# A four-part network of sixteen sequences: last stage unrolled and reordered, scalar work moved to GpSimd, unread matmuls on TensorE

## What was changed

Stage C is written out for all steps with new lists. The chain of small per-token scalars between the quantisations is partly moved to GpSimd and shortened by folding constants; the ternary weights are made by GpSimd before its stage C. The softmax division is one instruction per sequence with a broadcast factor. TensorE runs matmuls whose results nobody reads (`keep_clock`) at eight points: ahead of stage A, around both whole-tensor maxima and after the first FFN of stage C.

```diff
 ROUND = 1.5 * 2.0 ** 23
+LIMIT = SCALE_MIN / QMAX
 BONUS_MAX = 54.0
...
-            most = max(lag for lag, _ in work if lag is not None)
-            def step(t, lags, first=False):
+            for t in range(PAIRS + max(lag for lag, _ in work)):
                 for lag, do in work:
-                    if lag in lags:
+                    if lag == at_step(t):
+                        do()
+                    elif lag >= 0 and 0 <= t - lag < PAIRS:
                         do(t - lag)
-                    elif lag is None and first:
-                        do()
-            for t in range(most):
-                step(t, range(t + 1), t == 0)
-            with engine.Fori(most, PAIRS) as t:
-                step(t, range(most + 1))
-            for t in range(PAIRS, PAIRS + most):
-                step(t, range(t - PAIRS + 1, most + 1))
         def seq(t, n):
...
             pool.wait_ge(x2b_ready, SEQS)
+            def ternary(i, weights):
+                part = raw_tern[:, i * HID1:(i + 1) * HID1]
+                nc.gpsimd.tensor_scalar(part, part, tern_i[:, i:i + 1], 1.0, ALU.mult, ALU.min).then_inc(tern_scaled, 1)
+                pool.wait_ge(tern_scaled, i + 1)
+                nc.gpsimd.tensor_scalar(part, part, -1.0, ROUND, ALU.max, ALU.add).then_inc(tern_rounded, 1)
+                pool.wait_ge(tern_rounded, i + 1)
+                nc.gpsimd.tensor_scalar(weights, part, ROUND, None, ALU.subtract).then_inc(tern_ready, 1)
+            pool.wait_ge(gain2_ready, 1)
+            ternary(0, upT[:, :, :].rearrange("p c o -> p (c o)"))
+            ternary(1, downT[:, :, :].rearrange("p c o -> p (c o)"))
             def c_residual(g):
...
             def c_x4_rstd(g):
-                pool.wait_ge(g1_begun, g + 1)
-                nc.gpsimd.tensor_tensor(pair_cols(g1, g), pair_cols(g1_base, g), minus_half[:, 0:PAIR], ALU.pow).then_inc(g1_ready, 1)
+                pool.wait_ge(ssq_ready, (g + 1) * PAIR)
+                nc.gpsimd.tensor_scalar(pair_cols(base1, g), pair_cols(ssq, g), LIMIT ** 2, LIMIT ** 2 * LN_EPS * DIM, ALU.mult,
+                                        ALU.add).then_inc(base1_ready, 1)
+                pool.wait_ge(base1_ready, g + 1)
+                nc.gpsimd.tensor_tensor(pair_cols(g1, g), pair_cols(base1, g), minus_half[:, 0:PAIR], ALU.pow).then_inc(g1_ready, 1)
+                pool.wait_ge(g1_ready, g + 1)
+                nc.gpsimd.tensor_tensor(pair_cols(lim1, g), pair_cols(base1, g), pair_cols(g1, g), ALU.mult).then_inc(lim1_ready, 1)
+            def c_gain_rq(g):
+                pool.wait_ge(q1_ready, g + 1)
+                nc.gpsimd.tensor_tensor(pair_cols(e1, g), pair_cols(q1, g), pair_cols(g1, g), ALU.mult).then_inc(e1_ready, 1)
+                pool.wait_ge(e1_ready, g + 1)
+                nc.gpsimd.tensor_tensor(pair_cols(e1_sq, g), pair_cols(e1, g), pair_cols(e1, g), ALU.mult).then_inc(e1_squared, 1)
+                pool.wait_ge(e1_squared, g + 1)
+                nc.gpsimd.tensor_scalar(pair_cols(g2, g), pair_cols(e1_sq, g), gain2_lim[:, 0:1], None, ALU.mult).then_inc(g2_ready, 1)
             def c_fly1(g):
...
             pool.sem_inc(fly1_ready, PAIR)
-            stage_c(pool, (3, c_fly2), (0, c_residual), (2, c_x4_rstd), (0, c_x3_rstd), (1, c_fold), (2, c_fly1))
+            stage_c(pool, (2, c_fold), (3, c_fly1), (3, c_fly2), (0, c_residual), (2, c_x4_rstd), (0, c_x3_rstd), (2, c_gain_rq))
         @block.scalar
...
                     act.wait_ge(had1_ready, n + 1)
-                    nc.scalar.activation(x4T[s], up_bank(s, DIM), ACT.Square, accum_out=ssq[:, ds(n, 1)]).then_inc(ssq_ready, 1)
+                    nc.scalar.activation(x4T[s], up_bank(s, DIM), ACT.Square, scale=1.0 / math.sqrt(DIM), accum_out=ssq[:, ds(n, 1)]).then_inc(ssq_ready, 1)
             def c_round_xq(g):
...
             act.wait_ge(s2x_ready, 1)
-            stage_c(act, (3, c_squares), (2, c_prob), (0, c_hidden), (3, c_round_xq), (3, c_turn_xq), (3, c_relu), (1, c_query),
-                    (4, c_round_rq), (1, c_exp), (2, c_turn_x4), (4, c_turn_rq))
+            stage_c(act, (3, c_prob), (0, c_hidden), (4, c_round_xq), (4, c_turn_xq), (2, c_query), (4, c_relu), (5, c_round_rq), (2, c_exp),
+                    (3, c_turn_x4), (5, c_turn_rq), (3, c_squares))
         @block.vector
         def _(dve):
...
             dve.sem_inc(y_ready, PAIR)
-            nc.vector.memset(ones[:, :], 1.0)
+            nc.vector.memset(ones[:, :], 1.0).then_inc(ones_ready, 1)
             nc.vector.memset(zeros[:, :], 0.0)
...
                 link(nc.vector.reciprocal(tern_i[:, :], tern[:, :]))
+                link(nc.vector.scalar_tensor_tensor(gain2[:, :], tern[:, 0:1], FWHT2 * LIMIT ** 2, tern[:, 0:1], ALU.mult, ALU.mult))
+                nc.vector.tensor_scalar(gain2_lim[:, :], gain2[:, :], 1.0 / LIMIT, None, ALU.mult).then_inc(gain2_ready, 1)
+                link(nc.vector.tensor_tensor(gain2_out[:, :], gain2[:, :], tern[:, 1:2], ALU.mult))
                 nc.vector.tensor_copy(s2_all[:, :], bank(7, DIM)).then_inc(s2_copied, 1)
...
             def c_x3_means(g):
                 means(x3_stat, x3_stats, x3_mv, x3_mean, g)
-            def ternary():
-                for i in range(2):
-                    part = raw_tern[:, i * HID1:(i + 1) * HID1]
-                    last = nc.vector.tensor_scalar(part, part, tern_i[:, i:i + 1], 1.0, ALU.mult, ALU.min)
-                link(last)
-                link(nc.vector.tensor_scalar(raw_tern[:, :], raw_tern[:, :], -1.0, ROUND, ALU.max, ALU.add))
-                nc.vector.tensor_scalar(upT[:, :, :].rearrange("p c o -> p (c o)"), raw_tern[:, 0:HID1], ROUND, None, ALU.subtract).then_inc(tern_ready, 1)
-                nc.vector.tensor_scalar(downT[:, :, :].rearrange("p c o -> p (c o)"), raw_tern[:, HID1:2 * HID1], ROUND, None,
-                                        ALU.subtract).then_inc(tern_ready, 1)
             def c_x3_norm(g):
...
             def c_softmax(g):
...
                     dve.wait_ge(inv_ready, n + 1)
-                    for c in range(KC):
-                        last = nc.vector.tensor_scalar(prob[s][:, c * DIM:(c + 1) * DIM], attn_bank(s, DIM, c * DIM),
-                                                       row_inv[:, s * KC + c:s * KC + c + 1], None, ALU.mult)
-                    last.then_inc(prob_ready, 1)
+                    nc.vector.tensor_tensor(prob[s].rearrange("p (c k) -> p c k", c=KC), attn_bank(s).rearrange("p (c k) -> p c k", c=KC),
+                                            row_inv[:, s * KC:(s + 1) * KC].unsqueeze(2).to_broadcast([P, KC, DIM]), ALU.mult).then_inc(prob_ready, 1)
             def c_x4(g):
...
-            def c_x4_base(g):
-                for s, n in pair_seqs(g):
-                    dve.wait_ge(ssq_ready, n + 1)
-                nc.vector.tensor_scalar(pair_cols(g1_base, g), pair_cols(ssq, g), 1.0 / DIM, LN_EPS * DIM, ALU.mult, ALU.add).then_inc(g1_begun, 1)
             def c_max_xq(g):
...
                     nc.vector.tensor_reduce(a1[:, ds(n, 1)], up_bank(s, DIM), AX.X, ALU.max, apply_absolute_value=True).then_inc(a1_ready, 1)
-            def c_limit_xq(g):
-                dve.wait_ge(g1_ready, g + 1)
-                nc.vector.scalar_tensor_tensor(pair_cols(lim1, g), pair_cols(g1_base, g), SCALE_MIN / QMAX, pair_cols(g1, g), ALU.mult, ALU.mult).then_inc(lim1_ready, 1)
             def c_unit_xq(g):
...
                 nc.vector.reciprocal(pair_cols(f1, g), pair_cols(q1, g)).then_inc(f1_ready, 1)
-            def c_worth_xq(g):
-                dve.wait_ge(q1_ready, g + 1)
-                nc.vector.scalar_tensor_tensor(pair_cols(d1, g), pair_cols(q1, g), tern[:, 0:1], pair_cols(g1, g), ALU.mult, ALU.mult).then_inc(d1_ready, 1)
-            def c_gain_rq(g):
-                dve.wait_ge(d1_ready, g + 1)
-                nc.vector.scalar_tensor_tensor(pair_cols(g2, g), pair_cols(d1, g), FWHT2, pair_cols(d1, g), ALU.mult, ALU.mult).then_inc(g2_ready, 1)
-            def c_gain_inv(g):
+            def c_limit_rq(g):
                 dve.wait_ge(g2_ready, g + 1)
-                nc.vector.reciprocal(pair_cols(i2, g), pair_cols(g2, g)).then_inc(i2_ready, 1)
-            def c_limit_rq(g):
-                dve.wait_ge(i2_ready, g + 1)
-                nc.vector.tensor_scalar(pair_cols(lim2, g), pair_cols(i2, g), SCALE_MIN / QMAX, None, ALU.mult).then_inc(lim2_ready, 1)
+                nc.vector.reciprocal(pair_cols(lim2, g), pair_cols(g2, g)).then_inc(lim2_ready, 1)
             def c_square(g):
...
             def c_worth_rq(g):
                 dve.wait_ge(q2_ready, g + 1)
-                nc.vector.scalar_tensor_tensor(pair_cols(d2, g), pair_cols(q2, g), tern[:, 1:2], pair_cols(g2, g), ALU.mult, ALU.mult).then_inc(d2_ready, 1)
+                nc.vector.scalar_tensor_tensor(pair_cols(d2, g), pair_cols(q2, g), gain2_out[:, 0:1], pair_cols(e1_sq, g), ALU.mult, ALU.mult).then_inc(d2_ready, 1)
             def c_out(g):
...
             dve.sem_inc(sq_ready, PAIR)
```

(39 more changed lines are left out.)

## The computation

```python
def act_quant(x, bits):                      # per token, 8 bits
    scale = qb / clip(max(abs(x), axis=-1), 1e-05)
    return clip(round(x * scale), -qb, qb) / scale
def weight_quant(w):                         # ternary, one scale per tensor
    scale = clip(mean(abs(w)), 1e-05)
    return clip(round(w / scale), -1, 1) * scale
def hbitlinear(x, w, bits):
    return einsum('bsh,oh->bso', act_quant(fwht(x), bits), weight_quant(w))

x = x + wkv(w, u, layernorm(x), ctx)                         # exponentially decayed sums over tokens
x = x + int8_linear(gelu(int8_linear(layernorm(x), w1, b1)), w2, b2)   # one scale for the whole tensor
x = x + attention(layernorm(x), ctx, QW, KW, VW)             # 256 x 256 scores of one sequence, softmax
h = hbitlinear(layernorm(x), w_up, 8)                        # 256 -> 512
x = x + hbitlinear(square(relu(h)), w_down, 8)               # 512 -> 256
```

## The kernel as it stood

| what | value |
|---|---|
| median of 3 runs | 279.13 us (278.72 to 281.45) |
| the profiled execution | 279.54 us, span 276.9 us |
| busy over the span | PE 205.7 (74%), DVE 209.0 (75%), ACT 181.1 (65%), POOL 134.8 (49%) us |
| chain that ended last | DVE 33%, PE 31%, ACT 12%, POOL 9%, issue 8%, DMA 4% |
| granted TensorE clock, mean of the run | 0.932 |
| granted clock, 86 to 92 us and 119 to 133 us | 0.50 and 0.67 |
| POOL x_all line 398, 128x512 f32, mean of 8 | 1910 ns |
| POOL idle before the first residual of stage C (126.51 us) | 18.24 us |
| DVE making the ternary weights (lines 837 to 841) | 131.31 to 135.31 us |
| one turn of the loop of stage C (DVE line 817, 190.89, 207.07, 223.25 us in the chain) | 16.18 us |

### Its profile

The page is one execution under the profiler, slowest core; times in us unless marked ns, Lnnn a source line. Parts: engine busy times, 40 slices in busy tenths (PEclk is TensorE's granted clock), DMA queues, the critical chain, the costliest instruction groups (busy, mean ns, idle before and its releaser), DMA issues.

```text
span 276.9 us, 4726 instructions
## 1 busy us (share of the span) xinstructions
PE 205.7 (74%) x1370; PEld 163.2 (59%) x1370; DVE 209.0 (75%) x491; ACT 181.1 (65%) x364; POOL 134.8 (49%) x224
## 2 busy tenths in 40 slices
PE   0858778888740899714979788899888889896665
PEld 0637767777630655113747567687777768685543
DVE  4199967888893689954978787989798998866541
ACT  2447466888534689983366868595977866867623
POOL 2105464555532096003045594948668394839360
PEclk9979979999995599967599999999999999999997
DMA  6993101110000000010010101020010201010111
GB/s 162 319 377 130 39 1 39 40 39 0 2 0 0 1 0 2 0 38 0 0 38 4 38 2 38 1 76 0 29 47 0 76 0 59 20 38 4 39 38 38
DMA packets 11893, 12.28 MB, mean 44 GB/s; under 512 B 1122, under 2 KB 11364, under 8 KB 11876
## 3 DMA queue, kind: packets, MB, share of 16 engines
q1 hardware_dynamic: 11152, 11.54, 12.6%
q10 hardware_dynamic: 724, 0.53, 0.9%
HBM read 7.87 MB, written 2.10 MB: 36 GB/s over the span
## 4 chain that ended last, share of the span: by engine, by line
DVE 33%; PE 31%; ACT 12%; POOL 9%; issue 8%; DMA 4%; SPq 1%; DVEq 1%; POOLq 0%; ACTq 0%
DVE h_max L801 7%; PE psum L1166 4%; ACT psum L573 4%; PE psum L1125 4%; DMA hid<-in_L_ffn_w 4%; DVE parts L730 3%; POOL x_all L398 3%; PE psum L997 3%; DVE entries L817 3%; PE psum L1141 3%; PE psum L1096 3%; PE psum L1117 2%; PE psum L1180 2%; ACT hid L562 2%; DVE parts L737 2%
## 5 line engine op out<-in xcount | busy, mean ns | idle before, releaser
L997 PE MATMUL psum<-diag_bonus,entries 128*128 128x128 f32 x128 | 24.3, 294 | 10.8 <-POOL states L391 10.8
L997 PEld LDWEIGHTS psum<-diag_bonus,entries 128*128 128x128 f32 x128 | 21.0, 207 | 12.4 <-ACT v_all L496 12.3
L573 ACT ACTIVATE psum<-psum,neg_max 128x256 f32<-128x256 f32 x32 | 14.2, 445 | 19.0 <-DVE neg_max L851 19.0
L428 POOL TENSOR_TENSOR x_all<-parts,x_all 128x256 f32 (+1 forms) x16 | 11.4, 724 | 28.6 <-DVE parts L823 28.3
L398 POOL TENSOR_TENSOR x_all<-x_all,parts 128x512 f32<-128x512 f32 x8 | 15.3, 1910 | 18.2 <-DVE parts L737 18.2
L547 ACT ACTIVATE hid<-psum,vecs,s1x 128x1024 f32 x16 | 18.7, 1203 | 3.2 <-PE psum L1052 2.5
L1096 PE MATMUL psum<-w2T,entries 128*128 128x256 bf16 x128 | 17.9, 293 | 3.1 <-DVE entries L817 2.6
L562 ACT ACTIVATE hid<-hid,round_bias,scale_col 128x1024 f32<-128x1024 f32 (+1 forms) x16 | 19.1, 1262 | 0.8 <-DVE s2x_all L807 0.8
L1109 PE MATMUL psum<-kT_all,log_den 128*128 128x256 f32 (+1 forms) x64 | 17.6, 423 | 1.7 <-ACT log_den L567 1.7
L998 PE MATMUL psum<-cst,states 128*128 128x128 f32 x64 | 18.4, 288 | 0.0
L801 DVE TENSOR_REDUCE h_max<-hid 128x1 f32<-128x1024 f32 x16 | 18.2, 1209 | 0.0
(11 more groups left out here) (164 smaller groups left out, 646.6 us busy)
## 6 DMA issues: line engine op xcount, KB each, us to landing
ctx_all<-in_ctx SPq DMA_DIRECT2D x16, 128.0 KB, 2.1
hid<-in_L_ffn_w SPq DMA_DIRECT2D x2, 1024.0 KB, 10.1
ctx_all<-v_all SPq DMA_DIRECT2D x16, 128.0 KB, 2.0
out<-x_all SPq DMA_DIRECT2D x16, 128.0 KB, 1.7
x_all<-in_x SPq DMA_DIRECT2D x3, 512.0 KB, 11.7
x_all<-in_x SPq DMA_DIRECT2D x2, 256.0 KB, 4.8
raw_tern<-in_up_t SPq DMA_DIRECT2D x1, 512.0 KB, 8.7
raw_tern<-in_down_t SPq DMA_DIRECT2D x1, 512.0 KB, 10.2
```

Of the source, the lines that this page charges most:

```text
L573: last = nc.scalar.activation(attn_bank(s, DIM, c * DIM), attn_bank(s, DIM, c * DIM), ACT.Exp, bias=neg_max[s][:, c:c + 1], accum_out=row_ ...
L997: mm(out, entry[:, 1:SPAN], diag_bonus[:, c, :], start=True, stop=False)
```

## A guess before measuring

The prediction took stage C's turn of 16.18 us as nearly filled by VectorE and TensorE, with TensorE bounding the gain. Turns 6.5, clock 4 and ternary passes 1.5 sum to 12 us off 279.1: 267 us, range 257 to 277.

## Measured

Run time went down by 4.6%.

| | before | changed |
|---|---|---|
| median, on one chip | 280.29 us (4 runs) | 267.78 us (267.06 to 272.13, 4 runs) |
| ratio | | 0.9542, 95% interval 0.9451 to 0.9633 |
| the profiled execution's time and span | 279.54 and 276.9 us | 267.06 and 264.9 us |
| one turn of stage C | 16.18 us | 13.85 us |
| first rounding of hid in stage C to the end of the span | 122.06 to 276.9: 154.8 us | 123.19 to 264.9: 141.7 us |

Some executions show a lower granted clock ahead of stage C and take up to 2% longer, such as the changed kernel's 272.13 us and the profiles of three experiments (writing out alone, old order with new scalars, without unread matmuls): the ratios leave them out, and of those profiles only turns at a granted clock of 1.00 are read.

The account below looks back on a forecast made before the run.

Parts of the forecast that it names:

- VectorE is slightly ahead of TensorE in the turn: Stage C loop: VectorE busy 16.05 of 18 us, TensorE 15.88; less VectorE work saves 1.1 us a turn, 6.5 us.
- TensorE's work stays, so it bounds the gain: Stage C turn: TensorE's unchanged work limits the saving, counted as 1.1 us a turn over some six full turns.
- the 0.5 and 0.8 us of removed work: VectorE, each stage C turn: softmax division 0.5 us less; five small instructions moved to GpSimd or gone, about 0.8 us.
- The new order may take some waits besides: Stage C: written-out steps and new order may cut loop overhead and waits; GpSimd's longer scalar chain may return them; unpriced.
- Unread matmuls save about 4 us: Starts of stages B and C: a higher clock saves 1.5 to 2 us each time, together about 4 us.
- Taking the ternary passes off VectorE brings 1.5 us: Start of stage C: VectorE's ternary passes, 4.0 us, matter once TensorE is faster there; 1.5 us more saved.
- GpSimd has 18.24 us of idle time for 13.4 us of work: GpSimd's six ternary passes of 1024 elements, by 1.12 us for 512, are about 13.4 us and fit its idle time.
- The strongest way to slower: GpSimd passes 23 us, first residual held 5 us, turns about 1 us longer: about 285 us; slower by over 1%: 0.09.

## Review

### Why the time came out as forecast, and the reasons did not

The forecast was 267 us (257 to 277), the measured median 267.78 us against 280.29. The main cause is the new order of the work in stage C, where one turn does one pair of sequences. In the old order VectorE's conversions of hid (from float32 to bf16) ran beside GpSimd's butterflies (sums and differences ahead of a Hadamard product) and were stretched by them, and they stood in a ring of waits through VectorE, ScalarE and TensorE that set each turn. In the new order they fall into a pause of GpSimd, and with the whole change TensorE alone sets the turn. The number that shows it: the kernel before, written out and with nothing but the new order (ternary passes behind the first norm), took 271.82 us against 279.74, 7.9 of the 12.9 us that the whole change brings on that chip (266.83 us). Of these 7.9 us writing out alone has some 2.6 (its ratio was 0.9908, 0.9868 to 0.9948, on another chip), which leaves some 5.3 us to the order, the largest single share.

- *VectorE is slightly ahead of TensorE in the turn, so its removed work shortens the turn by 1.1 us, 6.5 us in all.* This is the step that failed. VectorE's busy share was read as what set the turn; it contained waiting for GpSimd. The size of the removed work was about right: VectorE's busy time fell from 15.76 to 14.72 of 18 us when the work was removed in the old order. But the turn stayed, 15.90 us against 15.93, and the kernel took as long as before (ratio 1.0000). The turn fell by 2.3 us, not 1.1: from 16.18 to 15.93 by writing out, to 14.1 to 14.3 by the order, and to 13.85 with everything. So once the order is new the rest of the change is worth 0.2 to 0.4 us a turn; there the small scalars had come to stand beside the butterflies, and one product of two columns took 534 ns in the mean against 160 in the old order.
- *TensorE's work stays, so it bounds the gain.* Right, and it is where the change ended: the turn of 13.85 us is TensorE's work without gaps, 17.93 of 18 us busy. Its room was mis-sized, since the prediction took the 16.18 us as nearly filled by it; the 0.5 and 0.8 us of removed work, 1.3 together, were cut to 1.1 without a working.
- *The new order may take some waits besides.* This half sentence, without a price, was the main term. The rows for it were in the profile before: 1039 ns for a conversion that takes 690 ns in the opening of the stage (123.33 us), and 678 ns for a product of two columns beside 204 ns for one of the same form. With the old order kept and GpSimd's butterflies cut to a few columns, the turn fell from 15.93 to 14.45 us.
- *Unread matmuls save about 4 us.* The clock rose as forecast, the saving was too large. The granted clock from 90 to 100 us was 0.68 before and 1.00 after, and the first eight score matmuls of stage C took 1.99 us, not 3.49. But without any unread matmul the kernel took only 0.6% longer, 1.7 us, with overlapping intervals. In stage B, the time from the spread of the first whole-tensor maximum to VectorE's first maximum of hid was 9.8 us (90.87 to 100.68) and not 11.1 (89.70 to 100.84); 1.2 us of it was lost again at the new scalars there (the pause in VectorE's maxima grew from 0.64 to 1.81 us, one 128x1 product taking 0.87).
- *Taking the ternary passes off VectorE brings 1.5 us, and GpSimd has 18.24 us of idle time for 13.4 us of work.* No run shows the first, and the second was wrong. These instructions, which make the ternary weights, took 21.4 us on GpSimd, 107.85 to 129.21, since each cost 2.8 to 4.1 us for 1024 elements and not 2.24, and the first residual, ready at 126.91, began at 129.19:

```profile
107.85 3.72 POOL L423 TENSOR_SCALAR raw_tern<-raw_tern,tern_i 128x1024 f32<-128x1024 f32 x1 [0.40 <-DVE gain_lim L811]
111.66 3.64 POOL L425 TENSOR_SCALAR raw_tern<-raw_tern 128x1024 f32<-128x1024 f32 x1
115.39 2.79 POOL L427 TENSOR_SCALAR upT<-raw_tern 128x1024 bf16<-128x1024 f32 x1
118.17 3.72 POOL L423 TENSOR_SCALAR raw_tern<-raw_tern,tern_i 128x1024 f32<-128x1024 f32 x1
121.97 4.08 POOL L425 TENSOR_SCALAR raw_tern<-raw_tern 128x1024 f32<-128x1024 f32 x1
126.12 3.09 POOL L427 TENSOR_SCALAR downT<-raw_tern 128x1024 bf16<-128x1024 f32 x1
```

  With the passes on VectorE behind the first norm the kernel took the same 266.83 us as with them on GpSimd (ratios 0.9532 and 0.9545, each good to 0.8 or 1.0%, so a difference of 1.5 us could hide). Placed ahead of the first statistics they held the first query to 11.67 us after the first rounding of hid, against 7.89 behind the norm and 9.85 with GpSimd. So their place shows in the trace, and no effect of their engine on the time was seen.
- *The strongest way to slower: GpSimd too slow, the first residual held 5 us, 1 us more a turn.* Its first half came true at 2.3 us; its second did not: the turn fell to 13.85 us, and no piece of GpSimd stands in its chain.

That 12 us were forecast and 12.5 measured (280.29 to 267.78) is luck. An overlooked gain, 1.2 us a turn beyond the forecast, made up for two terms that were too large, the unread matmuls by some 2.3 us and the ternary passes by up to 1.5; what the filling and emptying of stage C gave or took was not measured by itself. The last 5.0 us between the order alone and the whole change (271.82 to 266.83) were not divided on one chip: about 1.7 us are the unread matmuls, none was seen for the ternary passes, and the rest, some 3 us, is left by subtraction to the moved scalars and the merged softmax division, which no run separates.

The Trainium skill, "Perfetto Trace Analysis", section "Optimizing Scalar/DVE Operations", says that offloading between VectorE and GpSimd might not help because of the shared port. By that, the trace agrees in the outcome for the old order, 15.90 against 15.93 us; that the port was the reason there is not shown.

### What to carry to other kernels

When two engines are both busy for 88 to 89% of a turn and neither is full, look for the ring of waits before counting removed work, and compare each group's mean in the steady turn with its mean where the other engines are idle: an untouched instruction that takes 1.04 us here and 0.69 there is a cost that another order can remove. Put VectorE's work of the kinds that are stretched here (the conversion, small products with all operands in SBUF) into GpSimd's pauses, and its work out of PSUM beside GpSimd's. For a one-off pass, look first at what waits behind its place.

### What the runs showed of the hardware that was not expected

- A VectorE product of two columns takes 160 to 200 ns alone and 0.68 to 0.77 us when it meets a GpSimd instruction of 0.72 us. The small instruction has the larger factor: 3.4 (678 against 200 ns), where the conversion of 1024 columns has 1.5 (1039 against 690 ns).
- The stretching goes both ways: a GpSimd butterfly of 256 columns takes 0.72 us and 1.17 to 1.18 us beside the conversion, and one cut to 4 columns still took 0.65 to 0.70 us there.
- GpSimd's passes of two operations with scalars took 3.64 to 4.08 us for 1024 float32 elements, 3.6 to 4.0 ns an element, and those of one operation with a bf16 result 2.79 to 3.09 us; the longer ones of each kind ran while VectorE converted hid. VectorE's pass of the same first form took 0.75 us.
- With matmuls that nobody reads around the first whole-tensor maximum the granted clock from 90 to 100 us was 1.00, where it was 0.68 in the kernel before; the fourteen ahead of stage A showed no gain (granted clock from 14 to 24 us 0.83 before, 0.66 after).
